# One load for a tile's first chunks, a later low half, and new orders in the norm stage and the tail of a graph layer followed by attention

## The chip, the cores and the metric

The kernel runs on one core of a Trainium2 chip. A core has five engines that run side by side, each with its own queue of instructions: TensorE (PE, with its weight loads as PEld), VectorE (DVE), ScalarE (ACT), GpSimd (POOL) and SyncE (SP), which issues transfers. An engine goes on in program order and stops where it has to wait for a semaphore that another one raises. The metric is the time of one execution on the device in microseconds (us), as the median over runs.

## The reference

A graph convolution on 1250 nodes with 1024 features and 40000 random edges, followed by one transformer block. Cut to what is computed:

```python
def gnn(x, row, col, W, b):                 # 40000 edges and one self loop per node
    h = x @ W.T + b                         # 1250 x 1024
    deg = zeros(1250).at[row].add(1.0)
    norm = deg[row] ** -0.5 * deg[col] ** -0.5
    return segment_sum(norm[:, None] * h[col], row, 1250)

def ffn(src, ...):                          # 16 heads of 64, 8 experts, 2 chosen
    gate(Wsel) = top2(sigmoid(src @ Wsel))  # per head: 8 gates, the other 6 are zero
    q, k = rope(src @ Wq), rope(src @ Wk)
    v = sum_e gate_v[e] * (src @ Wv[e])
    o = softmax(q @ k.T / 8) @ v
    src2 = sum_he (o * gate_o[e]) @ Wo[h, e]
    src = ln(src + src2, ln1_g, ln1_b)
    return ln(src + relu(src @ W1 + b1) @ W2 + b2, ln2_g, ln2_b)

x = x + gnn(layernorm(x), edges, W, b)
x = x + ffn(layernorm(x))
```

## The kernel before

**Parts.** Every fp32 operand of a product is split into a high half (fp16) and a low half (what the high half lost, fp16), and a product is three fp16 matmuls: high x high, low x high, high x low. ScalarE mostly makes the high half, VectorE the low one. The weight of the graph layer comes in eight slabs of 128 rows, the experts' weights in chunks per head.

**Tiles.** The 1250 nodes are ten tiles (`NT`) of 125 (`T`). What a node's row gives is kept turned (`xT_hi`, `xT_lo`), 128 features by 125 nodes, eight of these a tile.

**Startup (to about 24.5 us).** VectorE makes the low halves of the first weight slabs (`low_of_transform`, L845) and walks over the edge positions (L855 to L896) to find, for each window of 25 target nodes, the chunk of 125 edges in which it starts. The result stands in `plan`, a row of integers in SBUF: five first chunks a tile, and for each tile a number of rounds and the rounds before it. POOL loads slab k into one of the two halves of `w_stage` when the low half of slab k - 2 is made; ScalarE makes the high half (L1330), VectorE the low half. The stage is the kernel's `arena`, which the profile gives as its name.

**Counting stage (24.5 to about 250 us).** The adjacency is a dense matrix of counts. For tile b, a chunk of 125 edges is turned into two one-hot matrices by VectorE: `one_hot` (L907 for sources, 256 wide, L909 for keys, 128 wide), where `firsts[v] + s` is a register value that says which column of edges is read. PE multiplies them (L1632) and adds the products up in PSUM. A tile has 30 fixed pairs (`FIXED`, five windows of `LEAD` = 6) and then a hardware loop (`Fori`) over rounds of ten, one round here. Ten one-hots form a ring (`RING`); VectorE waits for `hot_used` where PE has not read a slot yet. Between the pairs VectorE has other duties, at fixed numbers: `low_of_turned` of the tile (L901) behind number 4, `a_low` of tile b - 2 (L925) behind 12, the scale of the next tile (`scale_of_tile`, L931 and L932) behind 16, and in tile 0 the weight slabs' low halves behind the numbers of `TRANSFORM_LOW` and the bias row behind 26. Behind number 29 come the keys of the next tile (`block_keys`, L914) and two register loads, `rounds_of` (L581); behind the loop five more, `firsts_of` (L586), and the diagonal add for the tile before (`add_self`, L920). PE puts the transform of the tile before, x times the weight slabs (L1648, the bias in the same bank at L1642), in six of eight pieces among its counts by the table `parts`, the degrees (`degrees`, L1657 and L1659) of tile b - 2 behind number 25, and the last two pieces at the tile's end, behind the turn of the next tile (L1623). ScalarE copies sums (L1319), makes the high half of A (L1325), the statistics of a tile (L1303 to L1309), the normalised tile (L1335), the turned high half (L1284) and the raw copy of h (`keep_raw`, L1292).

**End of counting.** VectorE makes the root of the degrees (L993 to L995) and the low halves of the scaled h (L1010). POOL splits the gate weights `wsel` in three passes (`split`: high part L709, scaling L713, low part L715), once all ten low halves of A are there. PE then aggregates (L1718).

**Norm and gates (271.4 to 428 us).** Per tile: the aggregate is added to x on VectorE (L1053), normalised (L1059, L1063), turned on PE and split (L1284 high, L901 low), and multiplied by the gate weights (L1744) for two tiles at a time. VectorE then does the sigmoid (L1034, L1035), finds the best gate (`choose_best`, L1025 to L1029) and the second. In a turn for tile t it does `choose_best(t - 1)` first and the low half of tile t behind it, in the other order for the last tile alone.

**Heads (428 to 2800 us).** Sixteen heads with one order each for PE, VectorE and ScalarE. In "split" slots ScalarE makes the high halves of the next head's projection weights (`high_projections`). The last head has no next one; in its time POOL splits the eight slabs of `w1` by the same three passes, and in the tail the four of `w2`, from the two halves of `stage`.

**Tail (2800 to 2957 us).** The order `tail_order` is written out by hand and read by PE, VectorE and ScalarE alike, each doing its own part: "output" n is the last head's product of half a group of tiles (L1808), "add" n its addition (L1243), "statistics" the sums of a tile on ScalarE (L1564 to L1570), "scaled" its normalisation on VectorE (L1233 to L1235), "turn" its transposes (L1953), "halves" the split (L1284, L901), "hidden" n the first layer of the MLP (L1966), "relu" n (L1589, L1591), "hidden low" n (L1254), "product" the second layer (L1988), "finish" and "norm" the end of a tile.

## Time and profile before

| what | value |
|---|---|
| median of 3 runs | 2960.35 us (2959.66 to 2961.55) |
| the profiled execution | 2958.47 us |
| its span in the profile | 2956.7 us, 53718 instructions |
| mean granted TensorE clock | 0.987 |
| PE busy | 2812.9 us (95%) |
| DVE busy | 1974.3 us (67%) |
| ACT busy | 1331.7 us (45%) |
| POOL busy | 411.6 us (14%) |

The profile is of one execution. A busy time is the time in which the engine has an instruction under way; matmuls overlap in their pipeline. The clock is a share of TensorE's full speed: 1.00 is 2.4 GHz, and the lower level is 1.2 GHz. In the timeline a bracket behind a row gives the engine's idle time before it and what ended that: another engine's instruction on a line, or "issue", where the engine waited for nothing that the profile shows (its own sequencer was still at work on registers, loads or branches). Instructions of a sequencer (register loads, asserts) have an engine name with a q, as DVEq. Times count from the start of the span.

### The profile page before, as it was taken

The numbers are of one execution on the slowest core, as the hardware profiler recorded it, in microseconds if no ns is written. First come the engines' busy times: TensorE is split into PE (matmuls) and PEld (weight loads), VectorE is DVE, ScalarE is ACT, GpSimd is POOL, SyncE is SP. The second block draws the span as 40 slices with busy tenths as digits, with TensorE's granted clock in tenths as the row PEclk, the third lists the DMA queues.
The fourth block names the chain that finished last, engine by engine and source line by source line (L and its number), as shares of the span: only waits on it lengthen the run. The fifth ranks groups of instructions, "written<-read, shape, count | busy, mean of one in ns | idle before, by whom it ended". The sixth has DMA issues, their size and how long they took to land.

```text
span 2956.7 us, 53718 instructions
## 1 busy us (share of the span) xinstructions
PE 2812.9 (95%) x20209; PEld 1607.7 (54%) x20209; DVE 1974.3 (67%) x4509; ACT 1331.7 (45%) x2609; POOL 411.6 (14%) x286
## 2 busy tenths in 40 slices
PE   4888978999999999999999999999999999999998
PEld 2444545555555555555555555555555555555544
DVE  7886785757575757575757575757575757575775
ACT  3433443535353535353535353535353535353454
POOL 1001021111010101010101010101010102020340
PEclk9999988999999999999999999999999999999999
DMA  4231235302020203030303030303030303030344
GB/s 133 83 83 54 85 101 101 81 20 81 20 81 19 82 17 83 16 85 15 86 15 86 15 86 15 86 15 86 15 86 15 86 14 87 13 88 12 96 102 114
DMA packets 94387, 181.66 MB, mean 61 GB/s; under 512 B 8451, under 2 KB 56119, under 8 KB 94013
## 3 DMA queue, kind: packets, MB, share of 16 engines
q1 hardware_dynamic: 46300, 121.19, 13.8%
q10 hardware_dynamic: 43664, 41.61, 5.8%
q0 software_dynamic: 4176, 15.49, 2.7%
q8 instruction: 165, 2.70, 0.4%
q14 instruction: 82, 0.66, 0.1%
HBM read 160.98 MB, written 22.40 MB: 62 GB/s over the span
## 4 chain that ended last, share of the span: by engine, by line
PE 76%; DVE 16%; issue 3%; ACT 2%; DVEq 2%; DMA 0%; POOL 0%; ACTq 0%; POOLq 0%
PE ps L1841 25%; PE ps L1808 25%; PE ps L1824 7%; PE ps L1907 4%; PE ps L1872 2%; DVE pT L1161 2%; PE ps L1891 2%; PE ps L1892 2%; DVE h_hi L907 2%; PE ps L1718 2%; PE ps L1988 2%; DVE h_lo L909 2%; DVE mx L1154 1%; PE ps L1966 1%; DVE og L1187 1%
## 5 line engine op out<-in xcount | busy, mean ns | idle before, releaser
L1841 PE MATMUL ps<-wqkv_hi,xT_hi 128*128 128x512 f16 x1280 | 486.1, 380 | 3.2 <-DVE v L1131 3.2
L1808 PE MATMUL ps<-wo_hi,og_hi 128*128 128x512 f16 x1280 | 485.8, 380 | 3.0 <-DVE arena L1167 1.9
L1841 PE MATMUL ps<-wqkv_lo,xT_hi 128*128 128x512 f16 x1280 | 485.6, 379 | 0.0
L1841 PE MATMUL ps<-wqkv_hi,xT_lo 128*128 128x512 f16 x1280 | 485.5, 379 | 0.0
L1808 PE MATMUL ps<-wo_lo,og_hi 128*128 128x512 f16 x1280 | 485.4, 379 | 0.0
L1808 PE MATMUL ps<-wo_hi,og_lo 128*128 128x512 f16 x1280 | 485.3, 379 | 0.0
L1483 ACT ACTIVATE p<-ps,consts 125x500 f32<-125x500 f32 x400 | 269.0, 672 | 259.4 <-PE ps L1892 158.8
L1161 DVE TENSOR_TENSOR pT<-p,pT 125x500 f16<-125x500 f32 x400 | 299.5, 764 | 79.0 <-ACT pT L1485 79.0
L756 POOL TENSOR_TENSOR wo_lo<-stage,wo_hi 128x1024 f16<-128x1024 f32 x64 | 150.3, 2348 | 1329.2 <-ACT stage L1518 1329.2
L1167 DVE SCALAR_TENSOR_TENSOR arena<-ps,arena 125x512 f32<-125x512 f32 x312 | 214.3, 687 | 99.0 <-PE ps L1808 98.9
L1485 ACT ACTIVATE pT<-ps,consts 125x500 f16<-125x500 f32 x400 | 270.1, 675 | 0.0
L1154 DVE TENSOR_REDUCE mx<-ps 125x1 f32<-125x1000 f32 x160 | 190.8, 1193 | 106.0 <-PE ps L1872 105.8
L749 POOL TENSOR_TENSOR wqkv_lo<-stage,wqkv_hi 128x640 f16<-128x640 f32 x120 | 168.7, 1406 | 648.0 <-ACT stage L1506 648.0
L1824 PE MATMUL ps<-wqkv_hi,xT_hi 128*128 128x128 f16 x1280 | 223.0, 220 | 7.8 <-POOL wqkv_lo L769 7.8
L1824 PE MATMUL ps<-wqkv_hi,xT_lo 128*128 128x128 f16 x1280 | 222.8, 220 | 0.0
L1824 PE MATMUL ps<-wqkv_lo,xT_hi 128*128 128x128 f16 x1280 | 222.7, 219 | 0.0
L1841 PEld LDWEIGHTS ps<-wqkv_hi,xT_lo 128*128 128x128 f16 x1280 | 125.2, 98 | 151.7 <-issue 0.8
L1808 PEld LDWEIGHTS ps<-wo_hi,og_lo 128*128 128x128 f16 x1280 | 124.9, 98 | 152.1 <-issue 0.8
L1841 PEld LDWEIGHTS ps<-wqkv_hi,xT_hi 128*128 128x128 f16 x1280 | 125.2, 98 | 142.2 <-DVE v L1131 7.7
L1841 PEld LDWEIGHTS ps<-wqkv_lo,xT_hi 128*128 128x128 f16 x1280 | 125.4, 98 | 132.7 <-issue 0.5
L1891 PE MATMUL ps<-qkT 128*128 128x250 f16 x800 | 194.0, 273 | 3.6 <-ACT pT L1485 3.2
L1892 PE MATMUL ps<-qb,kb 65*128 65x250 f16 x800 | 194.6, 273 | 0.0
(271 smaller groups left out, 4903.5 us busy)
## 6 DMA issues: line engine op xcount, KB each, us to landing
go_b<-goT_dram ACTq DMA_DIRECT2D x160, 250.0 KB, 4.2
stage<-wqkv SPq DMA_DIRECT2D x120, 320.0 KB, 2.9
stage<-wo SPq DMA_DIRECT2D x64, 512.0 KB, 3.9
xb<-x SPq DMA_DIRECT2D x20, 448.0 KB
a_dram<-h_hi SPq DMA_DIRECT2D x10, 560.0 KB
h_lo<-a_dram SPq DMA_DIRECT2D x10, 560.0 KB
x_dram<-xb SPq DMA_DIRECT2D x10, 500.0 KB
x_dram<-rowvecs POOLq DMA_DIRECT2D x10, 500.0 KB, 18.0
```

The costliest lines, as they stand in the source:

```text
L749: pool.tensor_tensor(wqkv_lo[:, c, :], stage[:, c % 2, 0:WQKV], wqkv_hi[:, c, :], ALU.subtract)\
L756: pool.tensor_tensor(wo_lo[:, c - KD, :], stage[:, c % 2, :], wo_hi[:, c - KD, :], ALU.subtract)\
L1154: chain.done(dve.tensor_reduce(mx[:, 0:1], ps[0:T, 0:2, 0:4 * T], mybir.AxisListType.XY, ALU.max))
L1161: dve.tensor_tensor(pT_lo[:, j % 2, 2 * u:2 * u + 2, :, 0:T], p_block(j, u), pT_hi[:, j % 2, 2 * u:2 * u + 2, :, 0:T], ALU.subtract).then_ ...
L1167: dve.scalar_tensor_tensor(into, ps[0:T, 6 + n % 2, :], 1.0 / (SQ * SW), into, ALU.mult, ALU.add)\
L1483: act.activation(p32[:, n % 2, :], scores, ACT.Exp, bias=consts[0:T, C_LNP:C_LNP + 1], scale=1.0 / (SQ * SQ * P ** 0.5))
L1485: act.activation(pT_hi[:, j % 2, 2 * u:2 * u + 2, :, 0:T], scores.rearrange("p (t s c) -> p t s c", t=2, s=CH), ACT.Exp, bias=consts[0:T, ...
L1808: last = pe.matmul(ps[:, 6 + half, :], o_part_[:, j % 2, k, a, :], w_part[:, k, half * HALF:(half + 1) * HALF], start=(k == 0 and o_part_ ...
L1824: last = pe.matmul(ps[:, 2 + i % 2, 0:2 * P], x_part[:, k, i, :], w_part[:, k, 0:2 * P], start=(k == 0 and x_part is xT_hi and w_part is w ...
L1841: last = pe.matmul(ps[:, values_bank(i), :], x_part[:, k, i, :], w_part[:, k, 2 * P:WQKV], start=(k == 0 and x_part is xT_hi and w_part is ...
L1891: pe.matmul(into, qkT[:, 1, 2 * u + a, :], qkT[:, 0, CH * j:CH * (j + 1), 0:T], start=True, stop=False)
L1892: last = pe.matmul(into, kb[:, 2 * u + a, :], qb[:, CH * j:CH * (j + 1), 0:T], start=False, stop=True)
```

## The change

1. **Register loads.** `firsts_of` becomes one load of five registers without bounds checks. VectorE does it behind one-hot number 26 of the tile before, and the rounds' two loads behind number 28; before they stood behind the loop and behind the keys. PE takes its registers as before.
2. **Duties in the counting stage.** The low half of x moves from behind number 4 to behind number 9 (not in tile 0), `a_low` from 12 to 15, the scale from 16 to 22. One low half of a weight slab instead of two stands ahead of the walk, one behind it, and six instead of five in tile 0. PE has seven instead of six transform pieces among the counts, the first behind number 4 instead of 2, the degrees behind 29 instead of 25, and behind the last tile's loop the degrees are put between transform pieces.
3. **Gate weights.** POOL splits `wsel` when nine diagonal adds are done, not when all ten low halves of A are.
4. **Norm stage.** For even tiles the low half comes ahead of `choose_best`.
5. **MLP weights.** Of the split of `w1` and `w2`, POOL keeps the subtraction; the high part and the scaling go to ScalarE (`high_mlp`), for `w1` in the last head's "split" slots and for `w2` in the tail at a new step "weights".
6. **Tail.** Add 0 stands ahead of scaled 0, output 3 ahead of turn 0, and later adds and outputs one step earlier.

```diff
--- before.py
+++ after.py
@@ -40,7 +40,7 @@
 SUM_BANKS = (VB + 1) // 2
-TRANSFORM_LOW = (2, 8, 14, 20, 24)
+TRANSFORM_LOW = (2, 8, 14, 18, 22, 25)
 HALF = D // 2
@@ -502,14 +502,14 @@
...
-            then("turn", 0), then("add", 0), then("output", 2)
+            then("output", 2), then("scaled", 0), then("add", 1), then("output", 3), then("turn", 0), then("add", 2)
@@ -583,7 +583,10 @@
-            return [engine.value_load(plan[0:1, VB * b + v:VB * b + v + 1], min_val=0, max_val=NCH - 1) for v in range(VB)]
+            _, values = nc.values_load_multi_w_load_instructions(
+                plan[0:1, VB * b:VB * (b + 1)], engines=[engine], min_val=0, max_val=NCH - 1,
+                skip_runtime_bounds_check_because="a first chunk is clamped to the chunks there are")
+            return values
@@ -734,7 +737,7 @@
-            pool.wait_ge(a_lo_ready, NT)
+            pool.wait_ge(a_self, NT - 1)
             pool.wait_ge(sel_in, 16)
@@ -794,13 +797,16 @@
                 pool.wait_ge(mlp_in[c % 2], 16 * (c // 2 + 1))
-                split(w1_hi[:, c, :], w1_lo[:, c, :], stage[:, c % 2, 0:F], mlp_split, SPLIT * c)
+                pool.wait_ge(mlp_split, SPLIT * c + 2)
+                pool.tensor_tensor(w1_lo[:, c, :], stage[:, c % 2, 0:F], w1_hi[:, c, :], ALU.subtract).then_inc(mlp_split, 1)
             pool.wait_ge(o_ready, PER_HEAD * H + LATE)
...
                 pool.wait_ge(mlp_in[c % 2], 16 * (c // 2 + 1))
-                split(w2_hi[:, c - KD, :], w2_lo[:, c - KD, :], stage[:, c % 2, :], mlp_split, SPLIT * c)
+                pool.wait_ge(mlp_split, SPLIT * c + 2)
+                pool.tensor_tensor(w2_lo[:, c - KD, :], stage[:, c % 2, :], w2_hi[:, c - KD, :], ALU.subtract)\
+                    .then_inc(mlp_split, 1)
@@ -845,8 +851,7 @@
-            for k in range(2):
-                low_of_transform(k)
+            low_of_transform(0)
             dve.wait_ge(spans_spread, 1)
@@ -870,7 +875,7 @@
             dve.tensor_copy(walk[:, 6:7], walk_i[:, :]).then_inc(walk_ready, 1)
-            low_of_transform(2)
+            low_of_transform(1)
             dve.wait_ge(walk_turned, 1)
@@ -941,7 +946,7 @@
             following = rounds_of(dve, 0)
-            firsts = firsts_of(dve, 0)
+            firsts = firsts_of(mybir.EngineType.DVE, 0)
             for b in range(NT):
@@ -952,19 +957,22 @@
                     one_hot(slot, firsts[v] + s, v, b % 2)
-                    if number == 4:
+                    if number == (9 if b else 4):
                         low_of_turned(b, 0, 6)
-                    if number == 12 and b >= 2:
+                    if number == 15 and b >= 2:
                         a_low(b - 2)
-                    if number == 16 and b + 1 < NT:
+                    if number == (22 if b else 16) and b + 1 < NT:
                         scale_of_tile(b + 1)
                     if b == 0 and number in TRANSFORM_LOW:
-                        low_of_transform(3 + TRANSFORM_LOW.index(number))
+                        low_of_transform(2 + TRANSFORM_LOW.index(number))
                     if b == 0 and number == 26:
                         low_of_bias()
+                    if number == 26 and b + 1 < NT:
+                        upcoming = firsts_of(mybir.EngineType.DVE, b + 1)
+                    if number == 28 and b + 1 < NT:
+                        following = rounds_of(dve, b + 1)
                 if b + 1 < NT:
                     block_keys(b + 1)
-                    following = rounds_of(dve, b + 1)
                 with dve.Fori(0, rounds) as i:
@@ -974,8 +982,7 @@
                         one_hot(slot, column, v, b % 2)
-                if b + 1 < NT:
-                    firsts = firsts_of(dve, b + 1)
+                firsts = upcoming
                 if b >= 1:
@@ -1076,10 +1083,11 @@
                 sigmoid(t - 1)
-                if t == NT - 1:
+                early = t % 2 == 0 or t == NT - 1
+                if early:
                     low_of_turned(t, NT, 4)
                 choose_best(t - 1)
-                if t < NT - 1:
+                if not early:
                     low_of_turned(t, NT, 4)
@@ -1527,6 +1535,18 @@
+                def high_mlp(c):
+
+                    if c == 0:
+                        act.wait_ge(values_ready, NT * H)
+                    act.wait_ge(mlp_in[c % 2], 16 * (c // 2 + 1))
+                    act.wait_ge(mlp_split, SPLIT * c)
+                    hi = w1_hi[:, c, :] if c < KD else w2_hi[:, c - KD, :]
+                    staged = stage[:, c % 2, 0:F] if c < KD else stage[:, c % 2, :]
+                    act.activation(hi, staged, ACT.Copy, scale=SW).then_inc(mlp_split, 1)
+                    act.wait_ge(mlp_split, SPLIT * c + 1)
+                    act.activation(staged, staged, ACT.Copy, scale=SW).then_inc(mlp_split, 1)
+
                 for what, j, n in scalar_order():
@@ -1553,6 +1573,8 @@
                         high_projections(n)
+                    if what == "split" and n < KD and h + 1 == H:
+                        high_mlp(n)
@@ -1578,6 +1600,10 @@
                     statistics(norm_number(what, n), fin[n % 5])
+                if what == "weights":
+                    if n == 0:
+                        act.wait_ge(o_ready, PER_HEAD * H + LATE)
+                    high_mlp(KD + n)
                 if what == "halves":
@@ -1661,7 +1687,7 @@
-            parts = {2: 0, 7: 1, 11: 2, 15: 3, 19: 4, 23: 5}
+            parts = {4: 0, 7: 1, 11: 2, 15: 3, 19: 4, 23: 5, 27: 6}
             pe.wait_ge(zeros_ready, 1)
@@ -1680,7 +1706,7 @@
                         transform(b - 1, range(parts[number], parts[number] + 1))
-                    if number == 25 and b >= 2:
+                    if number == 29 and b >= 2:
                         degrees(b - 2)
@@ -1697,10 +1723,12 @@
                 if b >= 1:
-                    transform(b - 1, range(6, KD))
-            transform(NT - 1)
+                    transform(b - 1, range(7, KD))
+            transform(NT - 1, range(0, 3))
             degrees(NT - 2)
+            transform(NT - 1, range(3, 7))
             degrees(NT - 1)
+            transform(NT - 1, range(7, KD))
...
             pe.matmul(ps[0:1, 7, 0:1], many[:, 0:1], ones16[:, 0:1], start=True, stop=True).then_inc(many_summed, 1)
```

How this moves the instructions is told by the program order of an engine. First VectorE between the fixed pairs and the loop of tile 0, before; L581 are the loads of the rounds, each with its register step and its assert (`ISA x2`), L968 is the start of the loop:

```order
L914 TENSOR_SCALAR keys<-edges 125x328
L581 TENSOR_LOAD plan
L581 ISA x2
L581 TENSOR_LOAD plan
L581 ISA x2
L968 UNCONDITIONAL_BRANCH
L968 ISA
L907 ISA
L907 TENSOR_SCALAR h_hi<-h_hi,edges 125x256
```

Behind that loop, at L586, stood five more loads of this kind. After the change, VectorE in tile 0 from one-hot number 26 (L914 is now the second one-hot of a pair, L912 the first):

```order
L914 TENSOR_SCALAR h_lo<-h_hi,keys 125x128
L586 TENSOR_LOAD plan
L912 ISA
L912 TENSOR_SCALAR h_hi<-h_hi,edges 125x256
L914 ISA
L914 TENSOR_SCALAR h_lo<-h_hi,keys 125x128
```

and from number 28 to the start of the loop, which is now L976, with the keys at L919:

```order
L914 TENSOR_SCALAR h_lo<-h_hi,keys 125x128
L581 TENSOR_LOAD plan
L581 ISA x2
L581 TENSOR_LOAD plan
L581 ISA x2
L912 ISA
L912 TENSOR_SCALAR h_hi<-h_hi,edges 125x256
L914 ISA
L914 TENSOR_SCALAR h_lo<-h_hi,keys 125x128
L919 TENSOR_SCALAR keys<-edges 125x328
L976 UNCONDITIONAL_BRANCH
L976 ISA
```

The five loads with their checks became one load without register steps between two pairs; the two loads of the rounds, still with theirs, moved from behind the keys to between numbers 28 and 29, and nothing stands between the keys and the branch.

The second place is VectorE in the norm stage, in the turn of an even tile, before:

```order
L1035 RECIPROCAL sig<-sig 125x256
L1025 TENSOR_REDUCE best<-sig 125x32
L1026 TENSOR_TENSOR pick_b<-sig,best 125x256
L1027 TENSOR_TENSOR pick_b<-pick_b,consts 125x256
L1028 TENSOR_REDUCE best<-pick_b 125x32
L1029 TENSOR_TENSOR pick_a<-pick_b,best 125x256
L901 SCALAR_TENSOR_TENSOR xT_lo<-ps,xT_hi 128x8x125
L1053 SCALAR_TENSOR_TENSOR xb<-ps,dis,xb 125x1024
```

and after, where L906 is the low half of xT and L1032 to L1036 are `choose_best`:

```order
L1042 RECIPROCAL sig<-sig 125x256
L906 SCALAR_TENSOR_TENSOR xT_lo<-ps,xT_hi 128x8x125
L1032 TENSOR_REDUCE best<-sig 125x32
L1033 TENSOR_TENSOR pick_b<-sig,best 125x256
L1034 TENSOR_TENSOR pick_b<-pick_b,consts 125x256
L1035 TENSOR_REDUCE best<-pick_b 125x32
L1036 TENSOR_TENSOR pick_a<-pick_b,best 125x256
L1060 SCALAR_TENSOR_TENSOR xb<-ps,dis,xb 125x1024
```

The low half has moved ahead of the five steps of choosing.

The third is VectorE at the start of the tail, before (L1233 to L1235 are a scaling, L1243 is an add, L901 a low half):

```order
L1227 TENSOR_SCALAR b1c<-b1c 128x4
L1233 RECIPROCAL rstd<-std 125x1
L1234 SCALAR_TENSOR_TENSOR arena<-arena,mean,gv 125x1024
L1235 SCALAR_TENSOR_TENSOR arena<-arena,rstd,qkT 125x1024
L1243 SCALAR_TENSOR_TENSOR arena<-ps,arena 125x512
L1233 RECIPROCAL rstd<-std 125x1
L1234 SCALAR_TENSOR_TENSOR arena<-arena,mean,gv 125x1024
L1235 SCALAR_TENSOR_TENSOR arena<-arena,rstd,qkT 125x1024
L901 SCALAR_TENSOR_TENSOR xT_lo<-ps,xT_hi 128x8x125
L1243 SCALAR_TENSOR_TENSOR arena<-ps,arena 125x512
```

and after (L1241 to L1243 are a scaling, L1251 is an add, L906 a low half):

```order
L1235 TENSOR_SCALAR b1c<-b1c 128x4
L1251 SCALAR_TENSOR_TENSOR arena<-ps,arena 125x512
L1241 RECIPROCAL rstd<-std 125x1
L1242 SCALAR_TENSOR_TENSOR arena<-arena,mean,gv 125x1024
L1243 SCALAR_TENSOR_TENSOR arena<-arena,rstd,qkT 125x1024
L1251 SCALAR_TENSOR_TENSOR arena<-ps,arena 125x512 x2
L1241 RECIPROCAL rstd<-std 125x1
L1242 SCALAR_TENSOR_TENSOR arena<-arena,mean,gv 125x1024
L1243 SCALAR_TENSOR_TENSOR arena<-arena,rstd,qkT 125x1024
L906 SCALAR_TENSOR_TENSOR xT_lo<-ps,xT_hi 128x8x125
L1251 SCALAR_TENSOR_TENSOR arena<-ps,arena 125x512
```

Add 0 now stands ahead of the first scaling, and adds 1 and 2 between the first and the second. On ScalarE, the two passes over a slab of `w2` now stand between a tile's statistics and its turned high half.

## Rows read from the trace of the kernel before

**Rows 1.** By stretch: length, busy us (instructions) per engine, clock, DMA share, GB/s.
```profile
55.40:248.80 193.40, 172.01 (x1076) 94.70 (x1076) 157.99 (x770) 69.24 (x108) 0.00 (x0) 0.96 0.28 80
...
427.95:2649.20 2221.25, 2189.76 (x16413) 1266.73 (x16414) 1451.92 (x3081) 1015.44 (x2083) 319.83 (x195) 1.00 0.20 53
2649.20:2799.90 150.70, 146.94 (x1102) 84.69 (x1101) 98.79 (x205) 57.02 (x123) 31.35 (x28) 1.00 0.21 59
2799.90:2868.60 68.70, 59.15 (x300) 30.84 (x299) 55.35 (x57) 42.18 (x72) 26.49 (x18) 0.95 0.36 84
```

**Rows 2.** Timeline of DVE, counting stage: start, us, instruction, [idle before].
```profile
115.40 0.28 DVE L907 TENSOR_SCALAR h_hi<-h_hi,edges 125x256 f16<-125x256 f16 x1 [1.69 <-issue]
...
115.77 0.28 DVE L907 TENSOR_SCALAR h_hi<-h_hi,edges 125x256 f16<-125x256 f16 x1
...
121.77 0.29 DVE L920 TENSOR_TENSOR h_lo<-h_lo,consts 125x125 f32<-125x125 f32 x1 [2.69 <-issue]
```

**Rows 3.** Waits of DVE, 26 to 250 us: us in total, times, longest.
```profile
DVE h_hi L907 <- issue: 22.7, 11, 5.2
DVE h_lo L920 <- issue: 19.2, 8, 2.7
```

**Rows 4.** Line 586, VectorE's sequencer: ns min/median/max, first and last start.
```profile
L586 DVEq TENSOR_LOAD <-plan x50: 297/304/313, 26.4 to 230.2; - x50
...
L586 DVEq SEQ_ASSERT  x50: 23/23/23, 27.0 to 230.7; - x50
```

**Rows 5.** Timeline of PE, counting stage, 118 to 145 us.
```profile
119.35 0.29 PE L1693 MATMUL ps<-h_hi,h_lo 125*128 125x1 f16 x5
...
125.82 0.59 PE L1642 MATMUL ps<-h_lo 125*128 125x512 f16 x2 [0.94 <-ACT xT_lo L1292]
...
138.74 2.83 PE L1632 MATMUL ps<-h_hi,h_lo 125*128 125x256 f16 x10 [1.09 <-DVE h_lo L909]
141.49 0.27 PE L1693 MATMUL ps<-h_hi,h_lo 125*128 125x1 f16 x5
```

**Rows 6.** Timeline of DVE, from the first slabs to the end of tile 0.
```profile
15.33 1.22 DVE L845 SCALAR_TENSOR_TENSOR arena<-arena 128x1024 f16<-128x1024 f32 x1 [1.80 <-ACT arena L1330]
...
31.13 1.22 DVE L845 SCALAR_TENSOR_TENSOR arena<-arena 128x1024 f16<-128x1024 f32 x1
...
49.44 0.32 DVE L914 TENSOR_SCALAR keys<-edges 125x328 f32<-125x328 f32 x1
```

**Rows 7.** Timeline of ACT, the same stretch.
```profile
25.78 1.99 ACT L1330 ACTIVATE arena<-arena 128x1024 f16<-128x1024 f32 x2
...
30.31 0.99 ACT L1284 ACTIVATE xT_hi<-ps 128x1000 f16<-128x1000 f32 x1
36.30 1.06 ACT L1330 ACTIVATE arena<-arena 128x1024 f16<-128x1024 f32 x1 [5.00 <-DMA arena<-wg]
```

**Rows 8.** Timeline of DVE, end of the counting stage.
```profile
253.98 1.46 DVE L925 TENSOR_TENSOR aT_lo<-h_lo,aT_hi 125x1250 f16<-125x1250 f32 x1 [5.24 <-ACT aT_hi L1325]
...
266.93 3.75 DVE L1010 SCALAR_TENSOR_TENSOR h_lo<-xT_hi,dis,h_hi 125x512 f16<-125x512 f32 x1 [0.20 <-ACT h_hi L1379]
270.60 0.74 DVE L1010 SCALAR_TENSOR_TENSOR h_lo<-xT_lo,dis,h_hi 125x512 f16<-125x512 f32 x1
```

**Rows 9.** Timeline of POOL, the same stretch.
```profile
266.06 4.06 POOL L715 TENSOR_TENSOR wsel_lo<-arena,wsel_hi 128x2048 f16<-128x2048 f32 x1
```

**Rows 10.** Timeline of PE, the same stretch.
```profile
271.39 1.04 PE L1718 MATMUL ps<-h_hi,aT_hi 125*128 125x512 f16 x2 [5.88 <-DVE h_lo L1010]
```

**Rows 11.** Waits of PE, 300 to 405 us.
```profile
PE ps L1744 <- DVE xT_lo L901: 8.3, 4, 2.8
```

**Rows 12.** Timeline of DVE, norm stage.
```profile
345.66 0.42 DVE L1025 TENSOR_REDUCE best<-sig 125x32 f32<-125x256 f32 x1
```

**Rows 13.** Timeline of PE, start of the tail.
```profile
2810.32 1.93 PE L1953 MATMUL ps<-consts,arena 125*128 125x125 f32 x8 [4.11 <-DVE arena L1235]
```

**Rows 14.** Timeline of ACT, tail.
```profile
2840.43 0.68 ACT L1589 ACTIVATE h<-ps,b1c 128x500 f32<-128x500 f32 x1 [11.10 <-PE ps L1966]
```

8 lines of the change are left out of this document (4 added, 4 removed).

## The prediction

> **What bounds the kernel now.** I read the table of busy time by stretch first, then DVE's waits and its rows tile by tile in the counting stage, and last PE's waits in the later stages. An edit can only pay where TensorE (PE) stands idle or runs slowly. The reader is to see that this is not in the attention heads: PE is busy for 2189.76 of 2221.25 us in fifteen of them, 148.1 each, and only the last takes 150.70 [rows 1]. It is in the counting stage, where PE is covered for 172 of 193.4 us and its clock is granted at 0.96, and in the tail, 59.2 of 68.7 us. In the counting stage VectorE sets the pace: it builds one pair of one-hots per 0.36 us (115.40 to 115.77) [rows 2]; forty of them, a low half of x, a low half of A and the keys leave no slack. Its waits are put down to issue, to no other engine: 22.7 us in 11 waits in front of a one-hot and 19.2 us in 8 waits in front of the diagonal add [rows 3]. Those waits are register loads. Each load takes 0.304 us on VectorE's sequencer, and its assert of 0.023 starts 0.6 us behind the load's start: 0.62 us in all [rows 4]. Two loads and the start of the loop are the 1.69 us behind the keys; five loads (3.1 us) are the 2.69 us at the tile's end [rows 2].
>
> **Counting stage, tiles 1 to 8.** Of the 22.7 us, 5.2 are the seven loads ahead of tile 0, and about 2.3 the end of tile 0; the nine waits behind the keys make the rest, 1.69 each. So tiles 1 to 8 hold 8 x 1.69 + 19.2 = 32.7 us, 4.1 a tile. After the change the five firsts come in one load between one-hots 26 and 27, without asserts, and the rounds' two loads stand behind number 28. What hides them is how far the sequencer runs ahead. Five loads cost 3.1 and showed as 2.4 on average (19.2 / 8), 2.69 at most, so it is 0.4 to 1.0 us ahead, 0.7 on average. One firsts load (0.3) fits under it. The two rounds loads, 1.25 us, show with 0.25 to 0.85; I take 0.55. Behind the keys the engine is still waited for, and the loop's own start stays: 1.69 - 1.25 = 0.44. Kept: 1.0 a tile, saved 3.1, in eight tiles 24.8 us.
> Is PE late next? One tile goes from 119.35 to 141.49, 22.1 us. In it PE works from 119.35 to its wait of 1.09 us before 138.74, that is 18.3 us with 0.94 of waiting for the raw copy in it [rows 5]; the last ten counts, spread over 2.83 us by VectorE's pace, need 1.1 (256 columns each, 0.11 at 2.4 GHz). So PE needs 18.5 us, of which the mean clock of 0.96 (1.8 us of a tile at 1.2 GHz) costs 0.9. VectorE needs 22.1 - 3.1 = 19.0 us. It stays the bound, with 0.5 us to spare, 1.4 at the full clock. The moves of the low half of x to one-hot 9, of a_low to 15 and of the scale to 22 cost nothing by themselves: the same instructions in the same tile. They are needed, since VectorE now starts a tile some 2.7 us earlier against PE and ScalarE, and at number 4 it would stand before a high half that is not there. PE's seventh piece (1.3 us) goes under the one-hots.
>
> **Tile 0.** Here the change costs. The walk over the spans no longer waits for slab 1 (the 1.80 us before 15.33, and the 1.22 of its low half [rows 6]) and begins 3.0 us earlier; four loads of 0.62 fall away and with them a hiccup: the first one-hot comes at about 24, its 5.2 us of waiting [rows 3] down to 2. But the stage for the slabs has two halves, and POOL loads a slab only when the low half two before it is taken. Low half 1 now comes behind the walk and low half 2 behind one-hot 2 (25.0 to 26.1). From the start of a low half to the high half of the slab loaded behind it are 5.15 us (31.13 [rows 6] to 36.30 [rows 7]). Slab 4's high half is thus at 30.1 instead of 26.8 (the second of the two from 25.78), and ScalarE has the statistics of tile 1 and the high half of xT behind it, 3.5 us later (26.8 to 30.31 [rows 7]): ready at 34.7. VectorE stands at one-hot 4 from 26.9 to 34.7, and from there the last five slabs follow at the same 5.15 us: low 3 at 37.3, high 7 at 48.7, low 7 at 49.8, the bias (two rows of 1.06) at 51.9, the keys at 54.5 instead of 49.44 [rows 6]. The loads of rounds and firsts are covered by that wait, so the loop ends at 58.9, where before it ended at 55.1 (5.7 behind the keys) and waited 2.3 more. Cost: 1.1 us; bounds -1 (a slab lands earlier) and +3.
>
> **End of counting.** PE's next stage begins at 271.39, after 5.88 us of idle put down to h_lo [rows 10]; its first low half took 3.75 us on VectorE where the second took 0.74 [rows 8], and POOL's subtraction of the gate weights ran from 266.06 for 4.06 us [rows 9]. That split now waits for the ninth diagonal add only and runs some 12 us earlier: 3.0 us go. One transform piece (1.3 us) is gone from in front of tile 9's transform, and the degrees stand before its last piece, which takes another 1.2 off the way to the degree's root: -4.2 us. Against it: a_low(8), at 253.98 before [rows 8], would come 1.2 us earlier, just as POOL, whose first two passes take 1.9 each, begins its 4 us subtraction. If it has to wait, PE's degrees(8) slip by 2 us and -2.3 is left. I take -3.2, bounds -6 and -1.
> The Trainium skill (SBUF — State Buffer, "Who interferes with whom") says that a VectorE instruction with two SBUF inputs and a GpSimd instruction that reads SBUF exclude each other for the whole instruction, and the first to start wins. The 3.75 us agree. By that rule a_low(8), with both inputs in SBUF, waits if it starts second, and the sum has -2.3 here and not -4.2.
>
> **Norm and gates.** PE waits four times, 8.3 us, before the even tiles' logits for the low half of xT [rows 11], which VectorE makes behind five steps of choosing, 0.42 each and 2.3 with their gaps [rows 12]. Now it comes first for even tiles: the wait of 2.8 shrinks to 0.5, the three of 1.8 go. That is 7.8 at most; but VectorE is itself full in most pairs, and it may wait 0.4 for the high half, so the later pairs give 1.35 to 1.8 each. I take -6, bounds -7.8 and -4.
>
> **Last head.** POOL's three passes over each slab of w1 become one; high part and scaling go to ScalarE at the slots where earlier heads split their projections. The last head then does what the others do: 150.7 - 148.1 = 2.6, and I take 2.5 less, bounds 3 and 0 [rows 1].
>
> **Tail.** Before, PE waited 4.11 us for the first normalised tile [rows 13]. Four outputs now stand ahead of the first transpose, but output 3 needs add 1, which is behind scaled(0) on VectorE (done a little ahead of the transpose at 2810.32): I follow the order with 2.6 us an output, 2.58 a scaling, 1.12 a low half, 0.6 an add, and the first hidden product starts 2.4 us earlier. Then ScalarE, which had 11.10 us idle before 2840.43 [rows 14], takes two passes of 1.06 for each slab of w2: 2.65 statistics + 2.1 + 1.0 high half + 1.2 relu = 7.0 us a step against PE's 6.0. PE waits 2.7 us once, before the fifth hidden product, and about as much in its waits for scalings goes, since VectorE no longer shares with three passes of POOL a slab. From the fifth product on PE is the bound as before. With 0.4 for the clock behind fewer gaps the sum is 2.8 us less, bounds -4.5 and +2.
>
> **Sum.** -24.8 + 1.1 - 3.2 - 6 - 2.5 - 2.8 = -38.2 us on the profiled execution's 2958.5: 2920.3. The median of the runs is 1.9 above that execution, so 2922.
>
> **Rivals.**
> 1. The load of five registers costs as much per register as a single one: 5 x 0.304 = 1.5 us. It then shows with 0.8 at number 26 and eats the lead that hid the rounds: 1.05 and 0.44 more. Kept 2.1 a tile, not 1.0: 9 us worse, 2931. For it: no row shows such a load. Against it: the 0.304 look like latency. Chance 0.13.
> The Trainium skill (Runtime: NRT & Kernel Launch, "Instruction fetch mechanics") puts a TENSOR_LOAD at about 200 ns per register even in bulk, there for registers loaded from HBM; no run here shows it for this source. By it the load would take 1.0 us, an estimate, and the time would lie between my forecast and this rival.
> 2. PE becomes the bound, because it falls to the lower clock in every tile: its 18.5 us and the 0.94 of waiting make 19.4 us a tile instead of 19.0, and the ring of ten one-hots passes its stalls on. With another half us of stalls it is 8 us less gain, 2930. For it: the clock of 0.96; against it: fewer waits than before. Chance 0.12.
> 3. ScalarE's new passes or the order of the tail cost more than they give, PE waits before each hidden product: 8 us more, 2930. Chance 0.08.
> 4. Slower: VectorE's sequencer becomes the bound of the one-hots, since register operands out of a bulk load need more register work each. It issues a pair well within 0.36 us now; 400 pairs at 0.46 instead of 0.36 cost 40 us and eat the whole gain, and above 0.46 the kernel is slower, at 0.48 near 2970. The order shows the same two register steps per pair, which speaks against it. Chance 0.03.
> 5. The loads are not really merged or hidden and the stage keeps its pace: only the other edits, 13 us, 2947. Chance 0.03.
>
> **How the numbers follow.** My forecast has 0.61; its own range is 2914 to 2929. Rivals 1 to 3 stretch the upper end to about 2936 when two meet. Range 2913 to 2936; left out are rivals 4 and 5 and the tails of the others. Within 0.2% (6 us, what a measurement of this kernel can tell from no change) and slower have only rival 4 and its surroundings: same 0.02, slower 0.03, faster 0.95.
>
> **What would show it.** Tiles 19.0 us apart with 0.3 to 0.9 us idle behind number 28 and 0.44 behind the keys; a stand of 8 us before the first low half of xT; the first low half of h at 0.74 us; even logits without a wait but the first; the last head at 148.1; one wait of 2.7 us before the fifth hidden product. Tiles at 20 us, or waits for hot_used on VectorE, would make the prediction wrong.

## The result and the profile after

The changed kernel takes 2942.78 us (median of 5 runs, 2940.52 to 2944.06) beside 2960.35 us of the kernel before. The ratio is 0.9941 with a 95% interval of 0.9929 to 0.9954: 17.6 us less, where 38 less were forecast. The profiled execution took 2942.51 us; its span is 2940.6 us beside 2956.7.

By the events that end a stage (its first or last matmul, or a diagonal add), in us of the two profiled executions:

| stretch | before | after | difference | forecast |
|---|---|---|---|---|
| start to the first diagonal add (startup, tiles 0 and 1) | 78.0 | 79.5 | +1.5 | -2.0 |
| first to eighth diagonal add (tiles 2 to 8) | 152.8 | 142.3 | -10.5 | -21.7 |
| eighth diagonal add to the first aggregation | 40.6 | 38.0 | -2.6 | -3.2 |
| first aggregation to the last logits | 148.3 | 145.7 | -2.6 | -6 |
| last logits to the first head's transposes | 107.4 | 107.7 | +0.3 | 0 |
| from there to the last head's transposes | 2272.7 | 2269.5 | -3.2 | -2.5 |
| tail | 156.8 | 157.8 | +1.0 | -2.8 |

The table by stretch, for the stretches of [rows 1] at their new places (tiles 1 to 9, fifteen heads, the last head, the tail's first part):

```profile
61.20:239.90 178.70, 163.59 (x1082) 94.67 (x1082) 158.56 (x770) 69.06 (x108) 0.34 (x1) 0.97 0.31 86
413.50:2634.80 2221.30, 2189.86 (x16413) 1266.86 (x16414) 1451.57 (x3080) 1016.48 (x2083) 320.23 (x196) 0.99 0.20 53
2634.80:2782.70 147.90, 146.52 (x1101) 84.90 (x1100) 94.32 (x205) 66.05 (x139) 18.93 (x12) 1.00 0.19 51
2782.70:2852.30 69.60, 61.05 (x297) 31.21 (x296) 46.83 (x57) 49.75 (x79) 12.30 (x9) 0.93 0.39 95
```

The last head is what was forecast: 147.90 us, no longer 150.70, and its PE is busy for all but 1.4 of them. The counting stage is 14.7 us shorter and PE waits less in it, 15 us against 21. The tail's first part is 69.6 us long instead of 68.7, at a clock of 0.93 instead of 0.95.

VectorE's waits from 20 to 250 us, beside [rows 3]:

```profile
DVE h_hi L912 <- issue: 17.5, 20, 2.3
DVE xT_lo L906 <- ACT xT_hi L1292: 8.0, 1, 8.0
...
DVE h_hi L912 <- DVE keys L919: 4.0, 9, 0.5
DVE h_hi L912 <- PE ps L1658: 2.2, 4, 0.9
```

The reader is to see three things. The wait in front of the diagonal add, 19.2 us before, is gone, but 17.5 us in 20 waits still stand in front of one-hots. One wait of 8.0 us is new, in front of the low half of x in tile 0. And VectorE waits for PE, which has not read a slot of the ring: 2.2 us, nearly all of it in the three tiles in which the clock fell (0.64, 0.52 and 0.89 us, at 127, 168 and 209 us).

Where the 17.5 us lie is read from VectorE's rows at the end of tiles 2 and 3 (`L912`, `L914` the one-hots, `L919` the keys), beside [rows 2]:

```profile
93.08 0.29 DVE L912 TENSOR_SCALAR h_hi<-h_hi,edges 125x256 f16<-125x256 f16 x1 [0.73 <-issue]
...
94.86 0.29 DVE L912 TENSOR_SCALAR h_hi<-h_hi,edges 125x256 f16<-125x256 f16 x1 [0.97 <-issue]
...
95.22 0.33 DVE L919 TENSOR_SCALAR keys<-edges 125x328 f32<-125x328 f32 x1
95.99 0.29 DVE L912 TENSOR_SCALAR h_hi<-h_hi,edges 125x256 f16<-125x256 f16 x1 [0.44 <-DVE keys L919]
...
112.93 0.29 DVE L912 TENSOR_SCALAR h_hi<-h_hi,edges 125x256 f16<-125x256 f16 x1 [0.30 <-issue]
...
114.76 0.29 DVE L912 TENSOR_SCALAR h_hi<-h_hi,edges 125x256 f16<-125x256 f16 x1 [1.02 <-issue]
```

0.73 us behind number 26, where the firsts are loaded, 0.97 behind number 28, where the rounds are, and 0.44 behind the keys. Behind number 26 of the next tile it is only 0.30. Over tiles 1 to 8 the wait behind number 26 is 0.72 to 0.90 us, but 0.30 and 0.22 in tiles 3 and 7, and that behind 28 is 0.97 to 1.02, once 1.36. The loads themselves, by the sequencer's rows for the line, first of the changed kernel and then, for the experiment e1_align below, of the kernel in which each tile's five numbers begin at a multiple of four words:

```profile
L586 DVEq TENSOR_LOAD <-plan x10: 596/1192/1194, 23.0 to 214.0; - x10
```

```profile
L587 DVEq TENSOR_LOAD <-plan x10: 589/596/611, 23.9 to 211.2; - x10
```

The load of five registers costs 1.19 us for seven of the ten tiles and 0.60 for three, not 0.3. The three are tiles 0, 4 and 8, whose five numbers begin at words 0, 20 and 40 of `plan`.

Tile 0, VectorE (`L851` the low half of a slab, `L906` that of x) and then ScalarE (`L1338` the high half of a slab, `L1292` that of x), beside [rows 6, 7]:

```profile
35.25 1.20 DVE L906 SCALAR_TENSOR_TENSOR xT_lo<-ps,xT_hi 128x1000 f16<-128x1000 f32 x1 [7.99 <-ACT xT_hi L1292]
...
50.68 1.23 DVE L851 SCALAR_TENSOR_TENSOR arena<-arena 128x1024 f16<-128x1024 f32 x1 [0.90 <-ACT arena L1338]
...
56.19 0.29 DVE L912 TENSOR_SCALAR h_hi<-h_hi,edges 125x256 f16<-125x256 f16 x1 [1.32 <-issue]
...
56.56 0.33 DVE L919 TENSOR_SCALAR keys<-edges 125x328 f32<-125x328 f32 x1
```

```profile
30.63 1.06 ACT L1338 ACTIVATE arena<-arena 128x1024 f16<-128x1024 f32 x1 [6.74 <-DMA arena<-wg]
...
34.23 0.99 ACT L1292 ACTIVATE xT_hi<-ps 128x1000 f16<-128x1000 f32 x1
```

Slab 4's high half came at 30.63 after 6.74 us of idle for its transfer, the high half of x at 34.23, and VectorE stood for 7.99 us at its fifth one-hot. The keys came at 56.56, before at 49.44. Ahead of them the loads show with 1.32 us.

### The profile page after: what moved, and what is told of

Its sections match the earlier page's. It is cut to its first block, busy times and chain, and to the rows that moved or that the text cites. A ratio compares the mean times of both kernels' runs of the same rounds, so it can differ in the third digit from the quotient of the medians.

```text
span 2940.6 us, 53601 instructions
## 1 busy us (share of the span) xinstructions
PE 2804.6 (95%) x20209; PEld 1607.2 (55%) x20209; DVE 1962.3 (67%) x4509; ACT 1349.8 (46%) x2633; POOL 386.0 (13%) x262
## 4 chain that ended last, share of the span: by engine, by line
PE 77%; DVE 15%; ACT 3%; issue 3%; DVEq 1%; DMA 1%; POOL 0%; ACTq 0%; POOLq 0%
PE ps L1836 26%; PE ps L1869 26%; PE ps L1852 7%; PE ps L1935 4%; PE ps L1900 2%; PE ps L1920 2%; PE ps L1919 2%; DVE pT L1169 2%; PE ps L2016 2%; PE ps L1746 1%; DVE mx L1162 1%; DVE h_lo L914 1%; PE ps L1994 1%; DVE h_hi L912 1%; DVE og L1195 1%
## 5 line engine op out<-in xcount | busy, mean ns | idle before, releaser
L1836 PE MATMUL ps<-wo_hi,og_hi 128*128 128x512 f16 x1280 | 486.1, 380 | 2.9 <-DVE arena L1251 2.2
L1836 PE MATMUL ps<-wo_hi,og_lo 128*128 128x512 f16 x1280 | 486.1, 380 | 0.0
L1836 PE MATMUL ps<-wo_lo,og_hi 128*128 128x512 f16 x1280 | 485.8, 379 | 0.0
L1836 PEld LDWEIGHTS ps<-wo_hi,og_lo 128*128 128x128 f16 x1280 | 124.9, 98 | 152.3 <-issue 1.1
L1869 PEld LDWEIGHTS ps<-wqkv_hi,xT_hi 128*128 128x128 f16 x1280 | 125.2, 98 | 142.2 <-DVE v L1139 7.7
L1836 PEld LDWEIGHTS ps<-wo_hi,og_hi 128*128 128x128 f16 x1280 | 124.8, 97 | 128.0 <-issue 4.4
## 6 DMA issues: line engine op xcount, KB each, us to landing
x_dram<-rowvecs POOLq DMA_DIRECT2D x10, 500.0 KB, 18.8
```

The costliest lines, as they stand in the source:

```text
L1836: last = pe.matmul(ps[:, 6 + half, :], o_part_[:, j % 2, k, a, :], w_part[:, k, half * HALF:(half + 1) * HALF], start=(k == 0 and o_part_ ...
L1869: last = pe.matmul(ps[:, values_bank(i), :], x_part[:, k, i, :], w_part[:, k, 2 * P:WQKV], start=(k == 0 and x_part is xT_hi and w_part is ...
```

## The experiments

All are edits of the changed kernel unless the text says otherwise, and each time is given with that of the kernel before on the same chip. The intervals of the ratios are up to 0.0017 to either side, some 5 us, so effects of 1 to 4 us are read from the traces and not from the medians. There the clock of a stretch has to be looked at first: the same code took 142.2 us in one trace and 145.7 in another (the norm stage below, at 0.96 and 0.93).

**The register loads.** e1_align: the firsts of a tile begin at a multiple of four words.

```diff
+PLAN = 8 * NT
...
-        plan = sb("plan", [1, NW + 2 * NT], I32, gnn)
+        plan = sb("plan", [1, PLAN + 2 * NT], I32, gnn)
...
-                plan[0:1, VB * b:VB * (b + 1)], engines=[engine], min_val=0, max_val=NCH - 1,
+                plan[0:1, 8 * b:8 * b + VB], engines=[engine], min_val=0, max_val=NCH - 1,
...
```

> The changed kernel with one edit: the first chunks of a tile stand at a stride of eight words in the plan instead of five, so that every tile's load of five registers begins at a multiple of four words. In the changed kernel that load took 0.60 us in tiles 0, 4 and 8 (first word 0, 20, 40) and 1.19 us in the seven others. Theory A (the load is fetched in groups of four words and costs about 0.3 us a piece, 0.60 when it begins at a group): all ten loads at 0.60, the stall behind one-hot 26 falls from 0.73 to 0.2 or 0.3, the stall behind 28 stays near 1.0, tiles 20.3 -> 19.9, time 2942.8 - 3.5 = 2939. Theory B (a cost of 0.24 per register, the three short ones an accident of timing): seven loads stay at 1.19, time 2943. Theory C (TensorE is the bound of a tile by now): loads at 0.60, tiles still 20.3, VectorE waits for a slot of the ring instead, time 2943.

Measured: all ten loads at 0.59 to 0.61 us (the row above), tiles 2 to 8 19.9 us apart on average by their keys instead of 20.3, time 2935.65 us (before 2958.74; ratio 0.9919, 0.9903 to 0.9936). Theories B and C fall, and A holds in what it forecast. Its reason is not shown: five words touch two groups of four at whichever word they begin, so the number of groups alone does not give 1.19. The time is 3 us less than was expected from the tiles; the profiled execution had 2.1 of them in the norm stage, where nothing was changed and the clock was 0.95 instead of 0.93, so they are no effect of the load.

e2_align_spread: e1_align's edit, and the rounds' two loads stand apart, too.

```diff
-                    if number == 28 and b + 1 < NT:
-                        following = rounds_of(dve, b + 1)
+                    if number == 12 and b + 1 < NT:
+                        next_rounds = rounds_of(dve, b + 1, 0)
+                    if number == 19 and b + 1 < NT:
+                        following = next_rounds + rounds_of(dve, b + 1, 1)
```

> The kernel of e1_align, and the two single loads of the rounds stand behind one-hots 12 and 19 instead of both behind 28; the five firsts stay behind 26. Theory A (VectorE's sequencer runs about 0.65 us ahead of the engine, any single load of 0.62 fits under that, two in a row don't): no stall over 0.2 us is left at the loads, 1.0 us less a tile than e1_align, so 18.9, unless TensorE, which needs about 18.5 us and waits 0.7 to 0.9 for the raw copy of h, becomes the bound at 19.4 to 19.6: time 2930 to 2935. Theory C (TensorE or the ring is the bound at 20 us already): tiles stay near 20 and hot_used waits grow by what the loads lose: 2939 or more.

VectorE's waits in tiles 1 to 8 of this kernel, and the first of them in the changed kernel over the same tiles:

```profile
DVE h_hi L913 <- DVE keys L920: 3.6, 8, 0.4
DVE h_hi L913 <- PE ps L1661: 2.2, 10, 0.3
DVE h_hi L913 <- issue: 1.0, 5, 0.2
```

```profile
DVE h_hi L912 <- issue: 13.6, 17, 1.4
```

13.6 us of issue became 1.0: single loads of up to 0.62 us are hidden, two in a row are not. Tiles 2 to 8 are 18.3 to 19.3 apart, 18.8 on average, near the 19.0 that the prediction had worked out for its own order. Waits for PE stayed at 2.2 us in ten, of 0.3 at most, so PE is not the bound at this pace while it has its full clock, as it had here. The time is 2933.91 us (before 2958.74; ratio 0.9918, 0.9901 to 0.9934), but the profiled execution took 2926.81 with a mean clock of 0.991, the three others 2933.6 to 2934.7 with 0.988 or 0.989. Its counting stage had a clock of 1.00; where the others lost theirs no trace shows.

e3_loads_old: the loads as before (two behind the keys, five single ones behind the loop), everything else changed.

```diff
-                    if number == 26 and b + 1 < NT:
-                        upcoming = firsts_of(mybir.EngineType.DVE, b + 1)
-                    if number == 28 and b + 1 < NT:
-                        following = rounds_of(dve, b + 1)
...
+                    following = rounds_of(dve, b + 1)
...
-                firsts = upcoming
+                if b + 1 < NT:
+                    firsts = firsts_of(dve, b + 1)
```

> The changed kernel with the register loads as before: five single loads with bounds checks behind the loop, two behind the keys; the moved low halves, transform pieces, the norm stage and the tail stay as changed. If the loads carry the whole gain of the tiles: stalls of 1.7 us behind the keys and 2.1 to 2.7 at the tile's end come back, tiles 21.8 instead of 20.3, time 2942.8 + 12.4 = 2955, in tile 0 another 2 to 3 us. If the moved duties carry part of it (the low half at number 9, seven transform pieces under the one-hots), tiles stay under 21.5 and the time under 2952.

```profile
DVE h_lo L922 <- issue: 19.2, 8, 2.7
```

The 19.2 us in 8 waits of [rows 3] are back, tiles are 22.0 apart by their keys (before 21.9), and the time is 2956.51 us (before 2958.74; ratio 0.9993, 0.9984 to 1.0003). Without the loads no gain is left that could be told from none: each kernel against the one before on its own chip, the loads carry 15.3 of the 17.6 us. In the trace the first diagonal add comes 8.3 us later than before, and what lies behind it is 12.4 us shorter.

e11_before_loads: the loads' edit alone, on the kernel before.

```diff
-            return [engine.value_load(plan[0:1, VB * b + v:VB * b + v + 1], min_val=0, max_val=NCH - 1) for v in range(VB)]
+            _, values = nc.values_load_multi_w_load_instructions(
+                plan[0:1, VB * b:VB * (b + 1)], engines=[engine], min_val=0, max_val=NCH - 1,
...
+                    if number == 26 and b + 1 < NT:
+                        upcoming = firsts_of(mybir.EngineType.DVE, b + 1)
+                    if number == 28 and b + 1 < NT:
+                        following = rounds_of(dve, b + 1)
```

> The kernel before with the register loads of the change alone (one load of five behind one-hot 26, the rounds behind 28); every other duty, the slabs, the norm stage and the tail stay as before. Theory L1 (the low half of x has to move too: at number 4 VectorE now comes 1.5 to 2 us before the high half): a wait of that size for ScalarE in each tile, tiles 21.3 or more, tile 1 starts 3 us earlier than before, time 2951 to 2955. Theory L2 (the loads alone give what they gave in the changed kernel, 1.5 us a tile): tiles 20.3 to 20.4, time 2960 - 12 - 3 = 2945.

```profile
DVE h_hi L910 <- issue: 15.7, 19, 1.4
DVE xT_lo L904 <- ACT xT_hi L1289: 11.0, 9, 1.6
```

Theory L1: the loads alone turn into 11.0 us of waiting for the high half of x, in nine waits of up to 1.6. Tiles 2 to 8 are 22.0 apart by their diagonal adds, no shorter than the 21.8 of before, and the stage keeps only what tile 0 gains. Time 2955.91 us (before 2959.6; ratio 0.9984, 0.9974 to 0.9994). But the clock has a part in it. Two of the tiles, columns as in [rows 1]:

```profile
119.17:140.01 20.84, 18.36 (x124) 10.09 (x123) 17.90 (x88) 8.29 (x13) 0.00 (x0) 1.00 0.30 87
183.77:206.58 22.81, 20.55 (x124) 11.33 (x123) 18.24 (x87) 8.40 (x13) 0.00 (x0) 0.87 0.28 80
```

The wait for the high half of x is 0.8 us in the first and 1.4 in the second. In the kernel before, tiles took 21.6 or 22.2 us at any clock from 0.90 to 1.00. So the loads alone give some 0.5 to 1 us in a tile at the full clock and lose it at the lower one. With e3 this is the main finding on the tiles: on average the loads without the moved duties gave nothing there, the moved duties without the loads gave nothing, both together 1.5 us a tile.

**Tile 0.** e4_slabs_old: two low halves of slabs ahead of the walk again, one behind it, five in tile 0.

```diff
-TRANSFORM_LOW = (2, 8, 14, 18, 22, 25)
+TRANSFORM_LOW = (2, 8, 14, 20, 24)
...
-            low_of_transform(0)
+            for k in range(2):
+                low_of_transform(k)
...
-            low_of_transform(1)
+            low_of_transform(2)
```

> The changed kernel with the low halves of the weight slabs as before: two ahead of the walk, one behind it, five in tile 0 behind 2, 8, 14, 20, 24. Theory A (the 8.0 us stand at one-hot 4 of tile 0 comes from slab 4, which is loaded one low half later): the stand is gone or under 1 us, the keys of tile 1 come at 50 to 51 us instead of 56.6, time 2942.8 - 5.5 = 2937. Theory B (the slabs' transfers bound tile 0 in any order, and the stand would go elsewhere): keys of tile 1 at 55 or later, 2942.

VectorE's rows for the low half of x and the keys in tile 0 of it:

```profile
31.64 1.20 DVE L907 SCALAR_TENSOR_TENSOR xT_lo<-ps,xT_hi 128x1000 f16<-128x1000 f32 x1 [0.66 <-ACT xT_hi L1293]
...
49.67 0.32 DVE L920 TENSOR_SCALAR keys<-edges 125x328 f32<-125x328 f32 x1
```

Theory A: the stand is down from 7.99 to 0.66 us, the keys come at 49.67 instead of 56.56. Time 2934.21 us (before 2958.74; ratio 0.9916, 0.9899 to 0.9933): the new order of the slabs costs the changed kernel 6.9 us in the trace, and 7.0 by the medians if each kernel is taken against the one before on its own chip.

**Both.** e5_combo is e2_align_spread with the edit of e4_slabs_old.

> The kernel of e2_align_spread with the low halves of the weight slabs in the order of before (as in e4_slabs_old). Theory A (the gains of the loads and of the slabs are in different tiles and add up): keys of tile 1 at 48 to 50 us, tiles 18.9 apart, six us less than e2_align_spread: 2928. Theory D (in most executions TensorE's clock takes back what shorter tiles give: e2's profiled execution had a mean clock of 0.991 and 2926.8 us, its three others 0.988 or 0.989 and 2934): the profile, if of the second sort, shows a clock of 0.96 in the counting stage and tiles of 19.4 or more, and the time stays at 2928 to 2930 with a clock near 0.988.

Keys of tile 1 at 47.7, tiles 18.3 to 19.4 apart but for one of 20.4. 2921.49 us (before 2959.87; ratio 0.9870, 0.9854 to 0.9886). The gains add up, and three of its four executions had a clock of 0.990 or 0.991, so theory D is not borne out for them. The profiled one (0.988, 2925.99 us) lost time at 0.87 between 220 and 260 us and 1.65 us in the one long tile. That tile, and the same one of e10_best below, whose code for it is the same:

```profile
82.93:103.37 20.44, 18.68 (x123) 11.06 (x122) 18.09 (x87) 8.40 (x13) 0.00 (x0) 0.92 0.33 89
83.86:102.65 18.79, 17.03 (x123) 10.13 (x122) 17.81 (x88) 8.29 (x13) 0.00 (x0) 1.00 0.35 97
```

At 0.92 PE is busy 1.65 us longer and the tile is 1.65 us longer. So at this pace TensorE does become the bound in a tile in which its clock falls, and only there.

**End of counting.** e9_wsel_old: the split of the gate weights waits as before.

```diff
-            pool.wait_ge(a_self, NT - 1)
+            pool.wait_ge(a_lo_ready, NT)
```

> The changed kernel, only POOL's split of the gate weights waits for all ten low halves of A again. In the changed kernel the subtraction (243.52 to 247.59) lay beside the ninth low half of A, which took 5.12 us instead of 1.46, and PE waited 1.7 us for it; the first low half of h took 0.75 instead of 3.75. Theory W1 (the two exclude each other wherever they meet, so the move takes 3 us off one place and puts 1.7 on another): the ninth low half of A takes 1.46, the first of h 3 us or more, from the eighth diagonal add to the first aggregation 39.3 us instead of 38.0, time 2944. Theory W2 (the collision at the end costs nothing that PE feels): 38.0 us, 2943.

First VectorE and POOL of the changed kernel, where the subtraction (`L718`) meets the ninth low half of A (`L930`), then the same two engines of e9_wsel_old, where it meets the low halves of h (`L1017`):

```profile
243.79 5.12 DVE L930 TENSOR_TENSOR aT_lo<-h_lo,aT_hi 125x1250 f16<-125x1250 f32 x1 [4.33 <-ACT aT_hi L1333]
...
258.38 0.75 DVE L1017 SCALAR_TENSOR_TENSOR h_lo<-xT_hi,dis,h_hi 125x512 f16<-125x512 f32 x1 [1.14 <-ACT h_hi L1387]
```

```profile
243.52 4.07 POOL L718 TENSOR_TENSOR wsel_lo<-arena,wsel_hi 128x2048 f16<-128x2048 f32 x1
```

```profile
261.96 0.75 DVE L1017 SCALAR_TENSOR_TENSOR h_lo<-xT_hi,dis,h_hi 125x512 f16<-125x512 f32 x1 [1.05 <-ACT h_hi L1387]
262.63 4.55 DVE L1017 SCALAR_TENSOR_TENSOR h_lo<-xT_lo,dis,h_hi 125x512 f16<-125x512 f32 x1
```

```profile
262.22 4.41 POOL L718 TENSOR_TENSOR wsel_lo<-arena,wsel_hi 128x2048 f16<-128x2048 f32 x1
```

In both the VectorE instruction that starts behind POOL's ends 1.3 to 0.6 us behind POOL's end, at 248.91 and 267.18: 5.12 and 4.55 us for work of 1.46 and 0.74. The one that started ahead of it, at 261.96, kept its 0.75, and there POOL's subtraction took 4.41 us instead of 4.07. PE waited 6.9 us for h instead of 3.1; from the eighth diagonal add to the first aggregation it took 42.6 us, not the 39.3 of theory W1, and the time is 2946.45 us (before 2959.6; ratio 0.9955, 0.9938 to 0.9971). Part of the 42.6 is the clock: to the ninth diagonal add it took 18.8 us at 0.91, in the changed kernel 17.3 at 1.00. e7_tail_old, with the early split, had the same 18.8 at 0.91, and 39.5 us for the whole stretch. Beside that trace the move is worth 3.1 us. W1 has the mechanism, but the move is worth more than the 1.3 that it said.

e10_best: on e5_combo, the first two passes stay early, and the third waits for the ninth low half of A.

```diff
-            split(wsel_hi[:, :, :], wsel_lo[:, :, :], sel_stage, sel_split, 0)
+            pool.tensor_scalar(wsel_hi[:, :, :], sel_stage, SW, 0.0, ALU.mult, ALU.add).then_inc(sel_split, 1)
...
+            pool.wait_ge(a_lo_ready, NT - 1)
+            pool.tensor_tensor(wsel_lo[:, :, :], sel_stage, wsel_hi[:, :, :], ALU.subtract).then_inc(sel_split, 1)
```

> The kernel of e5_combo, and POOL's subtraction of the gate weights (only this third pass, the first two stay early) waits for the ninth low half of A, so that it falls between the ninth and the tenth. Theory W1: both low halves take 1.46 us and the first of h 0.75, PE's wait of 1.7 for the ninth is gone, 1 to 1.7 us less than e5_combo: 2920. Theory W2 or a subtraction that runs into the tenth low half: e5_combo's 2921.5 or one more.

The subtraction ran from 226.55 to 230.62, between low halves of A at 224.94 and 232.96 that took 1.46 us each, and PE's wait for the ninth fell from 1.7 to 0.4 us. Time 2919.98 us (before 2959.6; ratio 0.9870, 0.9853 to 0.9886), as expected, but within the uncertainty of e5_combo's: the trace shows that the collision is gone, and the medians can't price it.

**Norm stage.** e6_norm_old: the low half behind the choosing for even tiles too.

```diff
-                early = t % 2 == 0 or t == NT - 1
+                early = t == NT - 1
```

> The changed kernel with the norm stage's order as before (low half behind choose_best for even tiles too). From the first aggregation to the last logits it took 148.3 us before and 145.7 after, where the prediction had 6 less. Theory N1 (VectorE is the bound of the stage and only its own waits can go, 2.7 us of them): 148 us again, time 2942.8 + 2.5 = 2945. Theory N2 (the order gave about 6 and something else of the change took 3 back, as less cover for the high halves): 151 us, time 2949. Theory N3 (the order gives nothing, the 2.6 us are TensorE's clock, which was granted at 0.94 and 0.93 there): 146 us, 2943.

PE's waits for the low half of xT and for the last normalised tile (`L1649`, its turn) in the changed kernel and in this one, beside [rows 11], whose window leaves out the last pair of tiles:

```profile
PE ps L1772 <- DVE xT_lo L906: 7.1, 5, 3.9
PE ps L1649 <- DVE arena L1070: 5.6, 1, 5.6
```

```profile
PE ps L1772 <- DVE xT_lo L906: 12.2, 5, 3.9
PE ps L1649 <- DVE arena L1070: 3.3, 1, 3.3
```

The new order takes 5.1 us from the waits for low halves, and 2.3 of them come back in front of the last turn, which fits a VectorE that has the same work to do in either order. The stage took 149.5 us instead of 145.7. The stage in the changed kernel, in e6_norm_old and in e7_tail_old, whose code for it is that of the changed kernel:

```profile
259.90:405.70 145.80, 133.02 (x739) 74.95 (x740) 112.86 (x195) 77.50 (x111) 6.96 (x11) 0.93 0.28 91
261.70:411.50 149.80, 134.26 (x740) 75.96 (x740) 113.22 (x195) 77.53 (x111) 6.96 (x11) 0.93 0.27 89
264.10:406.60 142.50, 129.74 (x740) 74.05 (x740) 112.51 (x194) 77.53 (x111) 6.96 (x11) 0.96 0.29 93
```

Over the eleven profiled kernels with the new order the stage took 142.2 to 145.7 us, and its length goes with the clock: 142.2 at 0.96, about 144 at 0.95, 145.7 at 0.93. Over the three with the old order (before, e6_norm_old, e11_before_loads) it took 148.3, 149.5 and 150.1, at 0.94, 0.93 and 0.93. At the same clock of 0.93 the order gives 3.8 us: between N1 and N2, and N3 falls. The time is 2946.47 us (before 2959.87; ratio 0.9950, 0.9934 to 0.9967), 3.7 more than the changed kernel, which the intervals would not tell from none.

**Tail.** e7_tail_old: the tail's order as before, with the passes over `w2` on ScalarE.

```diff
-            then("output", 0), then("statistics", 0), then("output", 1), then("statistics", 1), then("add", 0)
-            then("output", 2), then("scaled", 0), then("add", 1), then("output", 3), then("turn", 0), then("add", 2)
+            then("output", 0), then("statistics", 0), then("output", 1), then("statistics", 1), then("scaled", 0)
+            then("turn", 0), then("add", 0), then("output", 2)
...
-                then("output", t + 3), then("add", t + 2)
-            then("add", 7)
+                then("add", t), then("output", t + 2)
+            then("add", 5), then("output", 7), then("add", 6, 7)
```

> The changed kernel with the tail's order as before (turn 0 behind scaled 0, outputs and adds later), the passes over w2 on ScalarE stay. From the last head's last transposes to the first hidden product it took 35.3 us before and 35.1 after, where the prediction had 2.4 less. Theory T1 (four outputs ahead of turn 0 only move the wait: 4.1 us in one place become 2.2 for an add and 2.1 for a scaling whose inputs came late because ScalarE and VectorE stood idle 3.6 and 3.3 us before turn 0): 35.3 us, time 2943 within one us. Theory T2 (the order gives 2.4 and the passes moved to ScalarE take it back): 37.5 us, time 2945.

PE's waits in the tail's first part, of the changed kernel and of e7_tail_old (`L1981` a turn, `L1836` an output, `L1994` a hidden product):

```profile
PE ps L1994 <- POOL wo_lo L808: 2.6, 1, 2.6
PE ps L1981 <- DVE arena L1243: 2.3, 2, 2.1
PE ps L1836 <- DVE arena L1251: 2.2, 1, 2.2
```

```profile
PE ps L1981 <- DVE arena L1243: 4.3, 2, 4.1
...
PE ps L1836 <- DVE arena L1251: 1.1, 2, 0.7
```

And why there is a second wait in the new order: ScalarE and VectorE of the changed kernel at the first turned tile:

```profile
2799.24 1.01 ACT L1292 ACTIVATE xT_hi<-ps 128x1000 f16<-128x1000 f32 x1 [3.59 <-PE ps L1981]
```

```profile
2800.28 1.20 DVE L906 SCALAR_TENSOR_TENSOR xT_lo<-ps,xT_hi 128x1000 f16<-128x1000 f32 x1 [3.34 <-ACT xT_hi L1292]
```

T1 holds: 35.2 us to the first hidden product in the old order, 35.1 in the new, time 2943.38 us (before 2959.87; ratio 0.9944, 0.9927 to 0.9960). The wait of 4.1 before turn 0 became 2.2 before output 3 and 2.3 before later turns, because ScalarE (3.59 us) and VectorE (3.34) stood idle until turn 0, which the new order puts later, and the next scalings came late by as much. The clock was 0.90 in both stretches. Of the eleven traces with the new order ten have 35.0 to 35.2 us and one, e2_align_spread at 0.95, 33.5; why that one is shorter is not shown.

e8_w2_pool: all three passes over `w2` on POOL again.

```diff
-                pool.wait_ge(mlp_split, SPLIT * c + 2)
-                pool.tensor_tensor(w2_lo[:, c - KD, :], stage[:, c % 2, :], w2_hi[:, c - KD, :], ALU.subtract)\
-                    .then_inc(mlp_split, 1)
+                split(w2_hi[:, c - KD, :], w2_lo[:, c - KD, :], stage[:, c % 2, :], mlp_split, SPLIT * c)
...
-                then("hidden", n), then("statistics", n + 6), then("weights", n), then("scaled", n + 5), then("turn", n + 5)
+                then("hidden", n), then("statistics", n + 6), then("scaled", n + 5), then("turn", n + 5)
```

> The changed kernel with all three passes over the four slabs of w2 on POOL again, w1's stay shared. From the first hidden to the first second-layer product it took 33.4 us before and 34.6 after, with a wait of 2.6 before the fifth hidden product. Theory T3 (ScalarE's step of 7.0 us against TensorE's 6.0 makes that wait, and the wait a stretch at the lower clock): 33.4 us, no wait of 2.6 but two of 1.1 to 1.4 for stretched scalings, time 2941.5. Theory T4 (the passes on POOL cost as much by stretching VectorE's scalings): 34.5 us or more, 2943.

```profile
PE ps L1979 <- DVE arena L1241: 4.6, 3, 2.1
```

From the first hidden product to the second layer it took 33.4 us instead of 34.6, and PE's wait of 2.6 us before a hidden product is gone; its waits for scalings grew from 2.3 to 4.6 us in three. So far T3 holds. The time, 2942.78 us (before 2959.87; ratio 0.9939, 0.9922 to 0.9955), shows no difference from the changed kernel, so 1.2 us are too little to be told by it. The wait's row names POOL's subtraction, which no hidden product needs; what it does need, VectorE's low half of x, ended at 2844.64, and PE went on at 2844.90. It came late because ScalarE did the two passes over the slab ahead of the high half.

The wait by itself costs nothing, though. The stretch in the changed kernel, and in e3_loads_old, whose tail is the same and has the same wait of 2.6 us:

```profile
2817.90:2852.50 34.60, 31.80 (x160) 16.51 (x161) 21.14 (x23) 24.80 (x38) 11.84 (x7) 0.95 0.60 136
2831.60:2864.50 32.90, 30.11 (x160) 16.04 (x161) 21.14 (x23) 24.77 (x38) 11.12 (x7) 1.00 0.57 132
```

At the full clock the passes on ScalarE are 0.5 us shorter than those on POOL, and the lower clock adds 1.7 us. It stood in this stretch in nine of the ten traced kernels with the passes on ScalarE, and in none of the four with them on POOL; why not in the tenth is not shown.

e12_best_w2 is e10_best with that edit.

> The kernel of e10_best with all three passes over w2 on POOL again (as in e8_w2_pool). Theory T3 (the passes on ScalarE cost 1.2 us in front of the second layer): 1.2 us less than e10_best, 2919. Theory T4 (they cost what they give): the same as e10_best within one us.

2918.04 us (before 2959.6; ratio 0.9864, 0.9848 to 0.9881), the shortest of all: 41.6 us less than before, some 24 less than the changed kernel, each against the one before on its own chip. It is 1.9 us below e10_best on the same chip, which the medians can't tell from T4's none; in the traces the stretch takes 33.4 us at a clock of 1.00 instead of 34.6 at 0.95, as T3 has it.

## Why the prediction was wrong

The direction was right and the size was not: 38 us less were forecast, 17.6 came, and the range's upper end, 2936, was passed by 7. The terms of the sum, one by one:

**Tiles 1 to 8 (forecast -24.8).** The step that failed is "one firsts load (0.3) fits under it". One load instruction with five registers was priced as one load of one register. It takes 1.19 us for seven tiles of ten and shows there with 0.7 to 0.9. The next term, "the two rounds loads ... I take 0.55", hung on it: the sequencer's lead of some 0.7 us, which the prediction read correctly from five loads, had just been used up when the rounds' loads came two one-hots later, so they showed with 1.0. The rest is 0.3 us a tile of waiting for PE, in tiles in which the clock fell. 0.44 behind the keys was right. Kept are 2.6 us a tile, not 1.0, and tiles 2 to 8 gave 10.5 us instead of 21.7. e1 and e2 show both parts: with the load at 0.60 and the three loads apart, tiles are 18.8 us long.
Rival 1 had this mechanism with 1.5 us for the load and 2.1 kept (its three parts, 0.8, 1.05 and 0.44, make 2.3), and a time of 2931; its chance of 0.13 was too small. The prediction said that 0.304 us "look like latency", which no row bore out.
The Trainium skill (Runtime: NRT & Kernel Launch, "Instruction fetch mechanics") has about 200 ns per register even in bulk. By that figure the load is 1.0 us, an estimate. The rows here have 0.24 us per register for five that begin off a multiple of four words, which is near it, 0.12 for five that begin on one, and 0.30 for a single one, which are not, and it is the rows that count here.

**That the moved duties are needed** was right, and e11 shows it: without them the loads gave nothing in the tiles on average, and VectorE waited 0.8 to 1.6 us a tile for the high half of x. **PE as the next bound (rival 2)** was wrong at the full clock: e2's tiles of 18.8 us run with no more waiting for PE than the changed kernel's. At the lower clock it has a share: the tile of e5 at 0.92 took 20.4 us. The prediction spread the lower clock evenly, 0.9 us in every tile; in the traces it falls in single tiles, three of the changed kernel's, and makes each of those longer. The 2.2 us of waiting for PE are what it cost VectorE there.

**Tile 0 (forecast +1.1).** The stand at number 4 was forecast with 7.8 us and measured 8.0, and the slabs behind it came 0.5 to 0.9 us later than worked out. The step that failed is "the loads of rounds and firsts are covered by that wait". That stand ends at 35 and the loads come behind number 26, at 53 and later, in the middle of one-hots that they hold up: 1.32 us. Another 0.8 was there at the bias already. The sum itself gives 1.5 and not 1.1 as written (58.9 less 55.1 and 2.3). The first diagonal add came 3.5 us later than forecast. The larger error was one of weight: a cost of 5 us for the slabs' order had been found and was netted against the gains of the loads; e4 measures it at 6.9, and it is the edit to undo.

**End of counting (forecast -3.2)** came out at -2.6. a_low(8) was hit as the prediction had it for its lesser case: 5.12 us beside POOL's 4.07. The sum is not sound as written: 3.0, 1.3 and 1.2 make 5.5 and not 4.2, and 4.2 less 2 is 2.2, so that the end fits is in part luck. The Trainium skill (SBUF — State Buffer, "Who interferes with whom") has a VectorE instruction with two inputs in SBUF and a GpSimd one that reads SBUF exclude each other, with the first to start as winner. The traces agree in both orders: 5.12 us for the one that began 0.27 behind POOL's, 0.75 for the one that began 0.26 ahead of it. e10 takes the collision away.

**Norm stage (forecast -6)**: 2.6 between the two traces, 3.8 at the same clock. The mechanism was right and the term too large: PE's waits for low halves fell by 5.1 us, to 7.1 from the 12.2 of e6, but the wait in front of the last turn grew from 3.3 to 5.6. The prediction said that VectorE is full in most pairs and took only 1.8 off for it. The other 1.2 us went back with the clock, 0.94 before and 0.93 after: e6, in the old order at 0.93, is 1.2 us longer than the kernel before. **Last head (-2.5)**: right, -2.8.

**Tail (forecast -2.8)** came out at +1.0. The failed step is "the first hidden product starts 2.4 us earlier": it starts 0.1 earlier. The prediction followed PE through four outputs ahead of turn 0 and did not follow ScalarE and VectorE, which turn 0 feeds. "PE waits 2.7 us once, before the fifth hidden product" was right to 0.1. The stretch is 1.2 us longer, which is the lower clock (0.95 instead of 1.00) and not the wait; the prediction had booked the clock as a gain of 0.4.

The misses add up to 3.5 + 11.2 + 0.6 + 3.4 + 3.8, less 0.4 that the rest gave more than forecast: 22.1 us between the forecast and the measured difference of the spans. What stays open is why a load that begins off a multiple of four words takes twice as long, and what decides in which stretches the clock falls. Executions of one kernel differ by up to 8 us with their mean clock (2926.8 at 0.991, 2934.3 at 0.988 in e2); an estimate from those two clocks, 0.003 of 2934 us, is 9 us of TensorE's work. No second execution of a kernel was traced, but stretches of the same code in different kernels show it, as the norm stage above.

## What to carry to other kernels

An instruction that does the work of five is priced by what it moves until a row shows otherwise; take its bound from five times the single one, and keep that bound in the range at full weight. The sequencer's lead of some 0.7 us hid one load of 0.6 at a time here: put register loads several instructions apart, not two or three in a row. Two edits of which each gives little or nothing alone (shorter issue, later duties) can give the whole gain together, and a third in the same change (the slabs' order) can take half of it back, so time them apart. Where an operation is moved ahead of another on one engine, follow what the delayed one feeds. Before two traces are compared by a few us, compare the granted clock of the stretch.

## What the runs showed of the hardware

- A load of five registers from SBUF on VectorE's sequencer took 0.60 us where the first word stood at a multiple of four words and 1.19 us where it did not; a single one took 0.30 to 0.32, whichever word it read, but for 0.55 in the first of all.
- The sequencer ran about 0.7 us ahead of VectorE: loads of 0.60 to 0.62 us between one-hots of 0.36 us a pair showed with 0.2 us at most when they stood apart, and with about 1.0 when two of them came in a row behind a third.
- A VectorE instruction with both inputs in SBUF that began 0.27 us behind a subtraction on GpSimd took 5.12 us instead of 1.46; one that began 0.26 us ahead of it was not slowed.
- The granted clock fell in single stretches, and not in the same ones in every trace. The same norm stage took 142.2 us at a mean clock of 0.96 and 145.7 at 0.93; the same stretch of the tail 32.9 us at 1.00 and 34.6 at 0.95. A tile that VectorE paced took 21.6 or 22.2 us at any clock from 0.90 to 1.00.
